# A staging pair and pad columns for the convolution tile of the fused scan and depthwise phase

**Profile.** One profiled execution on the slowest core, in us unless ns is written; L12 is line 12 of the kernel. 1 busy time (PEld: TensorE's weight loads), 2 busy tenths in 40 slices (PEclk: granted clock), 3 DMA queues, 4 the chain that ended last, 5 costly groups with the idle time before them and its releaser, 6 DMA issues. The chain is left out here.

```text
span 9883.3 us, 271461 instructions
## 1 busy us (share of the span) xinstructions
PE 7847.5 (79%) x118214; PEld 3992.5 (40%) x118214; DVE 7304.4 (74%) x6477; ACT 3988.4 (40%) x2886; POOL 1031.1 (10%) x1557
## 2 busy tenths in 40 slices
PE   8878885888888888565888688868879488888887
PEld 4553332333333333222444344434446255555554
DVE  7647777999999999797667566757652577777773
ACT  4310002444444444343444344434432355555553
POOL 0001110000000000010111111111110022222222
PEclk9989987999999999787889898979889799999999
DMA  9769987878878876775888688778869489989997
GB/s 322 245 190 355 350 293 166 238 222 215 237 218 221 232 214 199 200 199 138 227 224 234 173 233 231 212 186 236 233 164 241 98 161 171 170 164 171 170 171 128
DMA packets 1445059, 2087.97 MB, mean 211 GB/s; under 512 B 720966, under 2 KB 1091084, under 8 KB 1366924
## 3 DMA queue, kind: packets, MB, share of 16 engines
q1 hardware_dynamic: 1227404, 1534.59, 61.1%
q0 software_dynamic: 165632, 512.34, 20.6%
q10 hardware_dynamic: 51712, 37.76, 1.3%
HBM read 1390.67 MB, written 693.64 MB: 211 GB/s over the span
## 5 line engine op out<-in xcount | busy, mean ns | idle before, releaser
L1038 DVE TENSOR_TENSOR_SCAN sd_S<-sd_gate,sd_xn 128x2048 f32<-128x2048 f32 x256 | 1131.8, 4421 | 655.0 <-PE sd_ps L1100 647.4
L700 PE MATMUL ve_ps<-ve_S,held_w_dir 128*128 128x512 f32 x2048 | 1147.7, 644 | 495.3 <-DVE ve_S L686 493.2
L1149 PE MATMUL sd_ps_d<-sd_tile,sd_diag 32*32 32x510 f32 (+1 forms) x27648 | 1097.4, 681 | 478.9 <-DMA sd_tile<-x 460.2
L675 DVE TENSOR_TENSOR_SCAN ve_S<-ve_gate,ve_xn 128x1024 f32<-128x1024 f32 x512 | 1145.5, 2279 | 74.0 <-DMA ve_gate<-gates 46.2
L681 DVE TENSOR_TENSOR_SCAN ve_M<-ve_gate,ve_S 128x1024 f32<-128x1024 f32 x512 | 1145.4, 2279 | 2.8 <-DVE ve_S L678 2.8
L1042 DVE TENSOR_TENSOR_SCAN sd_M<-sd_gate,sd_S 128x2048 f32<-128x2048 f32 x256 | 1132.8, 4425 | 8.8
L1607 PE MATMUL ga_ps<-ga_rows,ga_w_att 32*32 32x512 f32 x28672 | 1025.4, 619 | 116.1 <-DMA ga_rows<-maps 88.0
L701 PE MATMUL ve_ps<-ve_M,held_w_neg 128*128 128x512 f32 x2048 | 1115.1, 628 | 0.0
L784 ACT ACTIVATE ve_img<-ve_ps 128x1024 f32<-128x1024 f32 x256 | 492.0, 1922 | 1329.2 <-PE ve_ps L701 1329.2
L1149 PEld LDWEIGHTS sd_ps_d<-sd_tile,sd_diag 32*32 32x32 f32 x27648 | 514.1, 109 | 982.0 <-issue 828.5
L700 PEld LDWEIGHTS ve_ps<-ve_S,held_w_dir 128*128 128x128 f32 x2048 | 393.7, 202 | 1114.8 <-issue 608.1
(11 more groups left out here) (194 smaller groups left out, 10278.1 us busy)
## 6 DMA issues: line engine op xcount, KB each, us to landing
ve_gate<-gates SPq DMA_DIRECT2D x518, 512.0 KB, 5.9
sp_xin<-x SPq DMA_DIRECT2D x128, 1024.0 KB, 9.3
iv_xin<-x SPq DMA_DIRECT2D x128, 1024.0 KB, 12.5
x<-iv_xin POOLq DMA_DIRECT2D x128, 1024.0 KB, 8.7
ve_img<-x SPq DMA_DIRECT2D x64, 2048.0 KB
pb<-ve_img SPq DMA_DIRECT2D x64, 2048.0 KB
sd_x_in<-x SPq DMA_DIRECT2D x512, 256.0 KB
sd_pb_in<-pb SPq DMA_DIRECT2D x512, 256.0 KB, 8.8
```

The lines of the kernel that those rows point to most:

```text
L675: dve.tensor_tensor_scan(flat(S[:, d, :], r), flat(gate[d], r), flat(xn, r), 0.0, ALU.mult, ALU.add).then_inc(step, 1)
L700: nc.tensor.matmul(out, w_pos[:, first + d, :], S[:, d, e], start=(d == 0 and extra is None), stop=False)
L1038: dve.tensor_tensor_scan(order(S[:, d, :], d), order(g, d), order(xs, d), 0.0, ALU.mult, ALU.add).then_inc(step, 1)
L1149: last = nc.tensor.matmul(ps_d[C * j:C * j + C, q, :].rearrange("p (r w) -> p r w", w=W)[:, :, c0:c1], diag[C * q:C * q + C, 3 * dy + dx, ...
```

**Old kernel.**

| what | us |
|---|---|
| time, median of 3 runs (range) | 9884.63 (9881.03 to 9887.64) |
| profiled execution, its own time | 9884.94 |
| its span in the trace | 9883.3 |
| PE busy in matmuls | 7847.5 (79%) |
| DVE busy | 7304.4 (74%) |
| ACT busy | 3988.4 (40%) |
| L1149 taps, 32x510 and 32x512, x27648 | 1097.4 busy; idle ahead of them 478.9, of that 460.2 for the load of sd_tile |
| L1156 edge matmuls, 32x4, x3072 | 84.6 busy |
| L1004 ACT, taps' sums to the output, x96 | 188.9, 1968 ns each, and 192 ns to read its accumulator |
| L1007 ACT, squares of the sums, x96 | 186.4, 1942 ns each, and 193 ns to read its accumulator |

**Reference program.**

```python
def _L2_conv_ref(x, w1, b1, w2, b2):
    pooled = x.mean(axis=(2, 3))
    hdn = jax.nn.relu(pooled @ w1 + b1)
    kernels = (hdn @ w2 + b2).reshape(b, NK, K, K)
    ...
    out = lax.conv_general_dilated(xg, wgt, window_strides=(1, 1), padding=[(pad, pad), (pad, pad)], feature_group_count=b * NK, ...)

# x is (16, 32, 256, 256) float32
x = x + _L0_conv_ref(_gn(x), ...)            # spectral layer
x = x + _L1_conv_ref(_gn(x), ...)            # four directional scans, mixed, ReLU
x = x + _L2_conv_ref(_gn(x), ...)            # depthwise 3x3, a kernel for each image and channel
x = x + _L3_conv_ref(_gn(x), ...)            # gate and attention
```

**Patch.** The rows of a tile are loaded into a pair of staging buffers, up to two steps ahead, and ACT copies each (128 x 10 rows x 256) into PE's tile, whose rows now have 264 columns with one pad column on either side of the 256. DVE fills the pad columns once for each image, and the missing rows at top and bottom go to the staging buffer. Every tap then reads 512 columns in plain order; the 32 edge matmuls, the edge tile and the two instructions that computed its weights are gone. ACT makes its copy for step n+1 ahead of the two passes over the sums of step n; on the load queue the rows now stand behind pb.

```diff
--- before.py
+++ after.py
@@ -844,7 +844,6 @@
 COL = 4
 TAPS = 9
 EARLY = 2
-ORDER = ((0, 1), (0, 0), (0, 2), (1, 0), (1, 1), (1, 2), (2, 0), (2, 2), (2, 1))
 
 
 def scan_depthwise_phase(nc, top, tag, b0, x1, pb, gates, io, ident, norm, x2, mv2, dw):
@@ -866,8 +865,9 @@
         sums, total, square = sb("sums", [P, GI, 2, NK]), sb("total", [P, GI, 2]), sb("square", [P, GI])
         ps = mem.enter_context(nc.psum_tensor(tag + "ps", [P, Q, 512], F32))
         if dw is not None:
-            tile, out = sb("tile", [P, RD + 2, W]), sb("out", [P, 2, Q, 512])
-            diag, edge = sb("diag", [P, TAPS, C]), sb("edge", [P, 2, 2])
+            tile, out = sb("tile", [P, RD + 2, PITCH]), sb("out", [P, 2, Q, 512])
+            staged = sb("staged", [P, 2, RD + 2, W])
+            diag = sb("diag", [P, TAPS, C])
             sums_d, total_d, square_d = sb("sums_d", [P, GI, 2, NK]), sb("total_d", [P, GI, 2]), sb("square_d", [P, GI])
             ps_d = mem.enter_context(nc.psum_tensor(tag + "ps_d", [P, Q, 512], F32))
         sem = lambda n: phase_sem(nc, mem, (tag + n))
@@ -877,7 +877,8 @@
         xn_ready, step, fwd_mixed, bwd_mixed, rectified, back, moved = (
             sem(n) for n in ("xn_ready", "step", "fwd_mixed", "bwd_mixed", "rectified", "back", "moved"))
         counted, closing = sem("counted"), sem("closing")
-        d_full, prepared, conved, evac, d_counted = (sem(n) for n in ("d_full", "prepared", "conved", "evac", "d_counted"))
+        prepared, placed, conved, evac, d_counted = (sem(n) for n in ("prepared", "placed", "conved", "evac", "d_counted"))
+        d_full = [sem(f"d_full{i}") for i in range(2)]
         o_out = [sem(f"o_out{i}") for i in range(2)]
         image, chunk = lambda n: b0 + n % GI, lambda n: n // GI
         flat = lambda v: v.rearrange("p q n -> p (q n)")
@@ -910,13 +911,13 @@
 
                 def load_rows(n):
                     b, k = dw["b0"] + n // ND, n % ND
-                    if n >= 1:
-                        sp.wait_ge(conved, n)
+                    if n >= 2:
+                        sp.wait_ge(placed, n - 1)
                     for q in range(Q):
                         r0 = 1 if (q, k) == (0, 0) else 0
                         r1 = RD + 1 if (q, k) == (Q - 1, ND - 1) else RD + 2
                         src = bass.AP(x2.tensor, (b * C * HW) + W + (q * QR + k * RD + r0 - 1) * W, [[HW, C], [W, r1 - r0], [1, W]])
-                        sp.dma_start(tile[C * q:C * q + C, r0:r1, :], src).then_inc(d_full, 16)
+                        sp.dma_start(staged[C * q:C * q + C, n % 2, r0:r1, :], src).then_inc(d_full[n % 2], 16)
 
                 load_x(0)
                 load_gates(0)
@@ -929,15 +930,17 @@
                 if dw is not None:
                     load_rows(0)
                 load_x(1)
+                if dw is not None:
+                    load_rows(1)
                 for n in range(STEPS):
                     if n + 2 < STEPS:
                         load_x(n + 2)
                     if n % GI == 0 and n // GI + 1 < NK:
                         load_gates(n // GI + 1)
-                    if dw is not None and n + 1 < STEPS:
-                        load_rows(n + 1)
                     if n + 1 < STEPS:
                         load_pb(n + 1)
+                    if dw is not None and n + 2 < STEPS:
+                        load_rows(n + 2)
 
             @block.gpsimd
             def _(pool):
@@ -996,6 +999,13 @@
                     act.activation(seen[:, :], summed_x[:, n % 2, :], ACT.Square, bias=neg[:, i:i + 1],
                                    accum_out=sums[:, i, 1, k:k + 1]).then_inc(counted, 1)
 
+                def place(n):
+                    act.wait_ge(d_full[n % 2], 64 * (n // 2 + 1))
+                    act.wait_ge(prepared, n + 1)
+                    if n >= 1:
+                        act.wait_ge(conved, n)
+                    act.activation(tile[:, :, COL:COL + W], staged[:, n % 2, :, :], ACT.Copy).then_inc(placed, 1)
+
                 def unload(n):
                     e, k = n // ND, n % ND
                     act.wait_ge(conved, n + 1)
@@ -1009,6 +1019,8 @@
 
                 act.wait_ge(small, 16 * (2 * Q + 1))
                 act.wait_ge(signed, 2)
+                if dw is not None:
+                    place(0)
                 normalise(0)
                 normalise(1)
                 for n in range(STEPS):
@@ -1020,6 +1032,8 @@
                         move(n - 1)
                         count(n - 1)
                     if dw is not None:
+                        if n + 1 < STEPS:
+                            place(n + 1)
                         unload(n)
                 rectify(STEPS - 1)
                 move(STEPS - 1)
@@ -1054,10 +1068,14 @@
                     if k == 0:
                         dve.tensor_tensor(diag[:, :, :], eye[:, :].unsqueeze(1).to_broadcast([P, TAPS, C]),
                                           dw["kern"][:, e, :].unsqueeze(2).to_broadcast([P, TAPS, C]), ALU.mult)
-                        dve.tensor_copy(edge[:, :, :], dw["edge"][:, e, 0:3:2].unsqueeze(1).to_broadcast([P, 2, 2]))
-                        dve.tensor_copy(tile[0:C, 0, :], m[0:C, :].to_broadcast([C, W])).then_inc(prepared, 1)
+                        dve.tensor_copy(tile[:, :, COL - 1:COL + W + 1:W + 1], m.unsqueeze(2).to_broadcast([P, RD + 2, 2]))
+                        if n >= 2:
+                            dve.wait_ge(placed, n - 1)
+                        dve.tensor_copy(staged[0:C, n % 2, 0, :], m[0:C, :].to_broadcast([C, W])).then_inc(prepared, 1)
                     else:
-                        dve.tensor_copy(tile[P - C:P, RD + 1, :], m[P - C:P, :].to_broadcast([C, W])).then_inc(prepared, 1)
+                        if n >= 2:
+                            dve.wait_ge(placed, n - 1)
+                        dve.tensor_copy(staged[P - C:P, n % 2, RD + 1, :], m[P - C:P, :].to_broadcast([C, W])).then_inc(prepared, 1)
 
                 dve.wait_ge(small, 16 * (2 * Q + 1))
                 dve.tensor_scalar(w_neg[:, :, :], w_pos[:, :, :], -1.0, None, ALU.mult).then_inc(signed, 1)
@@ -1136,26 +1154,17 @@
 
                 def taps(n, t0, t1, start):
                     if t0 == 0:
-                        wait_alone(pe, d_full, 64 * n + 64, passed)
-                        wait_alone(pe, prepared, n + 1, passed)
+                        wait_alone(pe, placed, n + 1, passed)
                         if not start:
                             wait_alone(pe, d_counted, n, passed)
-                    for at in range(t0, t1):
-                        dy, dx = ORDER[at]
-                        c0, c1 = (1 if dx == 0 else 0), (W - 1 if dx == 2 else W)
+                    for tap in range(t0, t1):
+                        dy, dx = tap // 3, tap % 3
                         for j in range(Q):
                             for q in range(Q):
                                 row = 2 * j + dy
-                                last = nc.tensor.matmul(ps_d[C * j:C * j + C, q, :].rearrange("p (r w) -> p r w", w=W)[:, :, c0:c1],
-                                                        diag[C * q:C * q + C, 3 * dy + dx, :],
-                                                        tile[C * q:C * q + C, row:row + 2, c0 + dx - 1:c1 + dx - 1],
-                                                        start=(at == 0), stop=(at == TAPS - 1), tile_position=(C * q, C * j))
-                    if t0 == 0:
-                        for j in range(Q):
-                            for q in range(Q):
-                                nc.tensor.matmul(ps_d[C * j:C * j + C, q, :].rearrange("p (r w) -> p r w", w=W)[:, :, 0:W:W - 1],
-                                                 eye[C * q:C * q + C, :], edge[C * q:C * q + C, :, :],
-                                                 start=False, stop=False, tile_position=(C * q, C * j))
+                                last = nc.tensor.matmul(ps_d[C * j:C * j + C, q, :].rearrange("p (r w) -> p r w", w=W), diag[C * q:C * q + C, tap, :],
+                                                        tile[C * q:C * q + C, row:row + 2, COL - 1 + dx:COL - 1 + dx + W],
+                                                        start=(tap == 0), stop=(tap == TAPS - 1), tile_position=(C * q, C * j))
                     if t1 == TAPS:
                         last.then_inc(conved, 1)
 
@@ -1175,7 +1184,7 @@
                 turn(STEPS - 1)
 
 
-def kernels_phase(nc, top, tag, NB, mv, norm, io, kern, shift, shift_near, edge):
+def kernels_phase(nc, top, tag, NB, mv, norm, io, kern, shift, shift_near):
 
 
     with Phase(nc) as mem:
@@ -1207,8 +1216,6 @@
                 ch.then(dve.tensor_tensor(kern, ps[:, 1, 0:TAPS * NB].rearrange("p (t b) -> p b t", t=TAPS),
                                           norm[:, :, 0].unsqueeze(2).to_broadcast([P, NB, TAPS]), ALU.mult))
                 ch.then(dve.tensor_reduce(total[:, :], kern, AX.X, ALU.add))
```

(7 more changed lines are left out.)

**Forecast.** The prediction took PE's chain and the transfers both to bound a step at 21.5 us (6.8 + 2.2 + 4.9 + 7.6), expected 23.3 us, so 2.6 us less in 96 steps, 250 us in all: 9640 us, range 9550 to 9780.

**Effect.** The edit saved 3.7% of the run time.

| | before | after |
|---|---|---|
| time, median (range), us | 9886.1 (9881.0 to 9891.1) | 9519.6 (9516.4 to 9523.5) |
| ratio, 95% interval | | 0.9629 (0.9613 to 0.9646) |
| span of the profiled execution, us | 9883.3 | 9516.3 |
| step of the scan with the convolution, mean of 93, us | 25.85 | 21.80 |

The kernel became 366.5 us faster. The steps are measured between the starts of ACT's pass from ps_d to the output, within the three phases: 93 x (25.85 - 21.80) = 377 us. The two gaps between those phases grew by 6.5 us together.

The account below looks back on a forecast made before the run.

Parts of the forecast that it names:

- the edge matmuls: On PE behind the early taps of each step: dropping them was taken to save about 1 us a step.
- 6.8 us from the end of the taps to the next: Between two steps' taps on PE: ACT's copy of 2.5 us and two passes over ps_d of 4.3 us, not 11.2.
- early taps 2.2: First 64 tap matmuls of a step on PE, without edges at 34 ns each: 2.2 us, where 4.2 us was read before.
- turn 4.9: Stretch on PE between the early taps and the other taps: taken as 4.9 us a step.
- other taps 7.6: Remaining 224 taps of a step on PE, at 34 ns each: 7.6 us.
- the transfers would bind at 21.5 us too: DMA transfers in each scan step: the same traffic at a share of about 1.05 instead of 0.87 needs 21.5 us.
- a wait of 2 to 3 us that would lower the clock: PE's remaining stall in each step: 2 to 3 us that may still lower the clock, a ground for expecting 23.3 us.
- the allowance: Added to each scan step for two limits at one height and the stall: the expected step was 23.3 us, not 21.5.

**Why the prediction had the direction and the sum right, and the time wrong.**

The forecast was 9640 us, 9550 to 9780; the kernel took 9519.6 us.

**The main cause.** Before, the convolution tile had one buffer, and its load could start only when the taps before were done; PE stood about 4.0 us in each step for it ((460.2 - 3 x 31) / 92). With a staging pair the rows are there a step ahead, and PE waits 1.65 us a step, for ACT. The mean step fell by 4.05 us, from 25.85 to 21.80: some 2.3 us are this shorter wait, and 1.8 us are faster early taps (the first two of the nine, with the edge matmuls that stood behind them). That the early load is the cause is shown by undoing it with the rest of the change left in: with the rows loaded after the taps again, on the load queue ahead of pb as before, and the copy behind ACT's two passes, the kernel took 10044.7 us, 525 us more than the changed kernel and 1.5% more than the kernel before. The copy then stood 526.6 us in all waiting for the load. The copy is the price, and the late load must be hidden for it to pay.

**The clock came with it.** The shorter wait also left the clock up: the granted clock of the stage went from 0.90 to 0.98 of full speed (2.4 GHz; the other level is 1.2 GHz), and early taps with their edge matmuls went from 3.8 to 2.0 us a step on average, at a mean granted clock of 0.58 before and 0.96 after. With the edge matmuls put back they took 2.5 us at 0.99, so some 1.3 us of the 1.8 go with the clock; the other 0.5 us are the edge matmuls, on which more below. With the copy done twice PE's wait was 3.8 us a step again, the clock 0.90 again, and the kernel took 9879.6 us, as before the change and 360 us more than after it: 224.5 us of that are the second copy itself, and the other 136 us fit early taps slower by 1.3 us a step, which makes 125 us; the stretch between the early taps and the other taps (the turn) grew by 0.4 us a step as well. The Trainium skill, in "TensorE: Matmul & The Clock Gate", Part 1, says that the array runs throttled at 1.2 GHz after idleness and at 2.4 GHz after sustained activity. The trace agrees: the early taps, which come right behind the wait, were granted 0.58 of full speed on average behind the 4.0 us before, 0.51 with the copy done twice, and 0.96 behind the 1.65 us after the change.

**The edge matmuls were no part of it.** The forecast dropped them from PE's sum, at a cost of about 1 us a step. Put back into the changed kernel, with zeros, so that they take their time and add nothing, they cost nothing (9515.4 against 9519.6 us): the way from early taps to turn grows by 0.5 us, and the way ahead of the early taps and the turn together shrink by as much (0.24 and 0.28 us). The edge matmuls were busy for 85 us before; that they are gone is not a gain of 85 us.

**What the prediction had right.** It added the step up from parts: 6.8 us from the end of the taps to the next (copy 2.5, two passes 4.3), early taps 2.2, turn 4.9, other taps 7.6, in all 21.5 us. In one step of the changed kernel the parts are 6.5 (the copy 2.34), 1.9, 5.1 and 8.0 us; the median step is 21.47 us. The 6.8 us it set against 11.2 us before, read in a single step; that step was a long one, as the mean was 9.3 us. The sum for the step after does not use the 11.2 us. What it left out is that the copy also waits for DVE's signal behind its last scan, which let it go in 45 steps. That this way is of about one length with the taps was not foreseen, so that the sum met the median step is in part luck.

**The step that failed** is the 1.8 us that it put on top of that sum, from 21.5 to 23.3 us. It had two grounds. One was that the transfers would bind at 21.5 us too, worked out as the share of 0.87 scaled to 1.05. But a share is the time in which packets are under way, and it grew less than the traffic: the changed kernel moved 270 GB/s at 0.94, where 230 GB/s had shown 0.87 (by proportion, 1.02). With the copy cut to one row of ten, and all rows loaded, the mean step was 21.04 us, many took under 20.2 us, and the kernel 9434.6 us, so 21.5 us was no limit. With nine tenths of the rows not loaded, it took 9501.9 us, 18 us less than the changed kernel: what transfers cost here is single late steps. The other ground was a wait of 2 to 3 us that would lower the clock. The wait is 1.65 us, and behind most of these waits the clock stayed up (0.96 in the early taps on average). The median step without the allowance gives 96 x (25.9 - 21.5) = 422 us less, which is too much; with the mean step of 21.8 us it is 9886 - 96 x 4.05 = 9497 us. So the due allowance was 0.3 us a step (21.8 - 21.5), not 1.8.

**What stays open.** After the change two ways have nearly one length: taps, copy and passes; and DVE's scans, whose signal stands behind the last scan even in steps in which nothing is prepared. The transfers lie close behind: late rows hold 11 of the copies back by about 10 us in all. That DVE's signal is what gave back part of the saved copy is read from ACT's waits (41 of the copies were let go by it when the copy was cut to one row of ten); moving the signal was not tried. What the early load is worth with no copy at all is not measured either; with the copy cut to one row of ten the kernel took 85 us less than the changed one. With two tiles and PE's loop written out for two steps the kernel took 10184.4 us, for another reason, which follows.

**What to carry to other kernels.**

Look for a load that waits for the reader of its only buffer: staging it costs a copy, and the copy pays if the load then lies a whole step ahead and the wait that is left is short. Price the chain that is left, and add for a second limit only what the rows show as waits; a high DMA share beside an engine that stands still is no proof that the transfers are full. Where a short wait replaces a long one, count the clock as well: a wait made 2.3 us longer by a second copy cost 3.7 us a step here.

**What was not expected of the hardware.**

Writing PE's loop out for two steps, so that two buffers alternate, made the kernel 3% slower than before. PE stood 475 us in the three phases in gaps of up to 7 us that no semaphore ended, and the instruction queue moved 8.75 MB in 534 packets, where the kernel before had 1.47 MB in 90: 444 packets more, 16.4 KB each. Over 45 rounds of the loop that is an estimate of about 10 packets or 160 KB in each round. The Trainium skill, in "Advanced Engine Details and Errata", ISA Cache, gives TensorE 128 KB in lines of 16 KB. The packet size agrees with it, and a loop of about 160 KB, worked out from the packets, would not fit where one of half that size would; that this is the reason is an inference, as no run with another size of loop was made.
